# A graph layer on one core: node transfers on ScalarE, blocks of 88 and 108 columns, two third parts to a group

## The chip, the cores and the metric

One Trainium2 chip, one of its cores. The metric is the device time of one execution in microseconds; the median of several runs is given. The engines are named TensorE (PE), VectorE (DVE), ScalarE (ACT), GpSimd (POOL) and SyncE (SP); transfers are issued by SP, ACT and POOL.

## What is computed

```python
h = jnp.maximum(_layernorm(x, axis=-1), 0.0)              # x: 100000 x 32
feat_src = (h @ W2s + b2s).reshape(n, H, F)               # H = 2, F = 32
feat_dst = (h @ W2d + b2d).reshape(n, H, F)
en, ev = feat_src[src], feat_dst[dst]                     # 25000 edges, dst sorted
e = leaky_relu(en + ev, 0.2);  e = sum(e * attn, axis=-1, keepdims=True)
alpha = segment softmax of e over edges with the same dst
msg = softmax(en * r_feat * alpha, axis=-1)
g_sum = segment_sum(msg, dst, n).sum over heads
out = x + (h + g_sum) @ W1 + b1
```

## The kernel before

Two streams share the core. **Nodes:** x is taken in 13 chunks of 125 partitions by 64 rows (`xm`, three buffers, `XB`); each is normed (`node_norm`, L1026 to L1037), transposed and multiplied by W1 (`node_units`), added to x (`node_adds`, L1045) and stored to `out`. SP issues these loads and stores (`move`, L471 and L473).

**Edges:** 25000 edges lie as 128 partitions by 196 columns, one run of sorted edges to a partition. The columns form two blocks, 64 and 132 (`CA`, `CB`). For each column POOL issues one indirect gather of x rows for dst and one for src (`gather`, L521); the src rows of the last 4 columns (`SINGLE`) are fetched instead by SP, one transfer a row, with indices loaded to registers (L504, L508). The columns go in 13 groups of up to 16 (`GROUPS`, numbered from 0), each group in units of 8: layer norm of the gathered rows (`edge_norm`, L1070 to L1080), products on TensorE, then `edge_unit` (L1088 to L1092) and `edge_score` (L1099 to L1113: the score, and the maximum and shift for the softmax of messages). The first four groups are block 0 (`GA`).

When a block's scores are there, `softmax(k)` makes its sums over segments, and the last part, `third(t)` (L1191 to L1239), makes messages, the running sums over columns and the products with W1, added to `base`; POOL then scatters whole columns to `out` (L585). A third part has 8 columns in block 0 and 12 in block 1. Block 0's eight third parts run one to a group in groups 4 to 11, interleaved with the group's own work; block 1's eleven run in the tail. Rows that cross partitions are set right by `fix(0)` and, after a border step between the blocks, `fix(1)`.

All orders are written out by hand, engine by engine, with semaphores. POOL's is: all gathers; a wait until all node chunks are stored (`s_store`); then all scatters by third part, each unit behind `s_row`, with fix 0's row ahead of block 1 and fix 1's ahead of the last third part.

Of the kernel before, what the change touches and what calls it, by code (L numbers as in the profile page):

```python
# [5 lines left out]
def gnn_kernel(nc, x, src, dst, edge_attr, W1, b1, W2s, b2s, W2d, b2d, attn, out):  # L6
# [17 lines left out]
    CA = 64  # L24
# [29 lines left out]
    GA = CA // NC  # L54
    GROUPS = groups_of(0, [NC] * GA, CA) + groups_of(CA, [NC] * (CB // NC - 1) + [12, CB % NC + 4], CB)
# [13 lines left out]
    assert T3[0] <= NG - 1 - GA  # L69

    def third_with(g):

        t = g - GA
        return t if 0 <= t < T3[0] else None

    def rows_before(g):

        return FIRST3[min(max(g - GA, 0), T3[0])]

# [29 lines left out]
    with ctx:  # L109
# [46 lines left out]
        scat_idx = sb("scat_idx", [EP, C], i32)  # L156
        fix_f = sb("fix_f", [EP, 2])
# [131 lines left out]
        dst_sorted = nc.dram_tensor("dst_sorted", [EP * C, 1], i32, kind="Internal").ap()  # L289
        attr_sorted = nc.dram_tensor("attr_sorted", [EP * C, HF], fp32, kind="Internal").ap()  # L290
# [16 lines left out]
        s_single = sem("s_single")  # L307
        s_again = sem("s_again")
# [80 lines left out]
        s_closeps = sem("s_closeps")  # L389
        s_scat = sem("s_scat")  # L390
        s_softmax = sem("s_softmax")
# [54 lines left out]

        block = ctx.enter_context(nc.Block(no_gpsimd_drain=True))

        @block.sync
        def _(sp):  # L450
# [14 lines left out]
            def move(m, out_of_x):  # L465
                u, n = CHUNKS[m]
                for p0, p1 in ((0, PA), (PA, PN)):
                    here = xm[m % XB][p0:p1, 0:n * U, :]
                    there = slice(u * U, (u + n) * U)
                    if out_of_x:  # L470
                        sp.dma_start(here, x_n[p0:p1, there, :]).then_inc(s_load[m % XB], 16)  # L471
                    else:
                        sp.dma_start(out_n[p0:p1, there, :], here).then_inc(s_store[m % XB], 16)  # L473

# [12 lines left out]
            move(0, True)  # L487
            load_indices(sp, 1, dst_idx, dst, s_dst)
            load_attr(0)
            for m in range(1, XB):  # L490
                move(m, True)
            load_attr(1)
            for m in range(M):
                u, n = CHUNKS[m]
# [5 lines left out]
                if m == 0:  # L500
                    sp.wait_ge(s_sorted, 1)
                    sp.wait_ge(s_src[1], 16 * IDX_DMAS[1])
                for p in range(EP * m // M, EP * (m + 1) // M):
                    _, edges = nc.values_load_multi_w_load_instructions(  # L504
                        src_idx[p:p + 1, SINGLE0:C], engines=[mybir.EngineType.SP], min_val=0, max_val=N - 1,
                        skip_runtime_bounds_check_because="src has nodes of x")
                    for j, v in enumerate(edges):
                        sp.dma_start(ends[p:p + 1, 0, SINGLE0 + j, :], x[ds(v, 1), :]).then_inc(s_single, 16)  # L508

        @block.gpsimd  # L510
        def _(pool):
# [87 lines left out]
            pool.wait_ge(s_scat, 16 * (C + 2))  # L599

        @block.scalar
        def _(act):
# [9 lines left out]
            load_indices(act, 1, src_idx, src, s_src)  # L612
            act.wait_ge(s_const, 1)
# [40 lines left out]

            for m in range(MBEFORE):
                node_square(m)
                node_sqrt(m)
                node_relu(m)

# [31 lines left out]
            for g, (c0, n) in enumerate(GROUPS):  # L691
                m = MBEFORE + g
                t = third_with(g)
# [3 lines left out]
                nc.scalar.activation(stde[:, 0:2 * n], vare[:, 0:2 * n], ACT.Sqrt, scale=1.0 / F, bias=eps[0:EP, :]).then_inc(s_estd, 1)  # L697
                if m < M:
                    node_square(m)
                if t is not None:  # L700
                    third_exp(t)
                for i in range(len(UNITS[g])):
                    edge_relu(g, i)
                if m < M:
                    node_sqrt(m)
                for i in range(len(UNITS[g])):
                    edge_small(g, i)
                if t is not None:
# [3 lines left out]
                if m < M:  # L712
                    node_relu(m)

# [12 lines left out]
        def _(pe):  # L727
# [93 lines left out]
            for g, (c0, n_all) in enumerate(GROUPS):  # L821
# [32 lines left out]
                if third_with(g) is not None:  # L854
                    pe.wait_ge(s_base, FIRST[g + 1])
                    third(third_with(g))
# [21 lines left out]
        def _(dve):  # L878
# [215 lines left out]
            def edge_products(g):  # L1094
                c0, n = GROUPS[g]
                return er[:, c0:c0 + n, :].rearrange("p c (h f) -> p (c h) f", h=H)

            def edge_max(g):
                V.reduce_max(mxe[:, 0:H * GROUPS[g][1]], edge_products(g), AX.X).then_inc(s_mx, 1)  # L1099

            def edge_shift(g):
                rr = edge_products(g)
                dve.wait_ge(s_mx, g + 1)
                V.tensor_tensor(rr, rr, over(mxe[:, 0:H * GROUPS[g][1]]), ALU.subtract).then_inc(s_shift, 1)

            def edge_score(g):
                c0, n = GROUPS[g]
                dve.wait_ge(s_base, FIRST[g + 1])
                V.tensor_tensor(leak[:, 0:n, :], leak[:, 0:n, :],
                                attn_ps.rearrange("p (a j) -> p a j", a=1).to_broadcast([EP, n, HF]), ALU.mult).then_inc(s_watt, 1)  # L1110
                edge_max(g)
                dve.wait_ge(s_watt, g + 1)
                V.reduce_sum(score[:, :, c0:c0 + n].rearrange("p h c -> p c h"),  # L1113
                             leak[:, 0:n, :].rearrange("p c (h f) -> p c h f", h=H), AX.X).then_inc(s_score, 1)
                edge_shift(g)

            def softmax(k):
                cols, n = block_cols(k), COLS[k]
                dve.wait_ge(s_score, (GA, NG)[k])
# [58 lines left out]
                dve.wait_ge(s_shift, (GA, NG)[k])  # L1178
# [4 lines left out]
            def third(t):  # L1183
# [6 lines left out]
                e4 = e3.rearrange("p (c h) f -> p c h f", h=H)  # L1190
                V.tensor_scalar(floor[:, :, 0:n], full[:, :, cols], 1e-9, None, ALU.max).then_inc(s_floor, 1)  # L1191
# [5 lines left out]
                dve.wait_ge(s_alpha, t + 1)  # L1197
                V.tensor_tensor(e4, er[:, cols, :].rearrange("p c (h f) -> p c h f", h=H),
# [56 lines left out]
            for g in range(NG):  # L1255
                m = MBEFORE + g
                t = third_with(g)
# [5 lines left out]
                lasts = third(t) if t is not None else iter(range(4))  # L1263
# [16 lines left out]
                edge_score(g)  # L1280
# [67 lines left out]
```

## Time and profile before

| | |
|---|---|
| median of 3 runs | 748.59 us (748.52 to 748.75) |
| the profiled execution, its own time | 749.23 us |
| its span, first to last instruction | 747.6 us |
| busy: POOL, DVE, PE, ACT | 562.0, 487.7, 313.8, 183.5 us |
| POOL transfers | 196 + 192 gathers, 196 + 2 scatters |
| SP single-row transfers | 512 |

Times in rows are microseconds from the span's start; the profile's line numbers are those of the kernel before. Busy times of POOL's transfers hold the making of their descriptors, not the landing.

### The profile page before, as it was taken

How to read it: one execution, taken by the hardware profiler on the slowest of the kernel's cores; microseconds unless marked ns; L12 is line 12 of the kernel's file. 1: busy time of each engine (PE TensorE's matmuls, PEld its weight loads, DVE VectorE, ACT ScalarE, POOL GpSimd, SP SyncE). 2: the span in 40 equal slices, each digit the busy share in tenths (PEclk: the TensorE clock that was granted, in tenths of full speed). 3: DMA queues.
4: the chain of work that ended last, by engine and by line, in shares of the span. 5: the costliest groups of instructions: out<-in, count | busy, mean ns of one | idle time of the engine just before them, and what ended most of it. 6: DMA issues, size and time to landing. Idle time of an engine off the chain costs nothing.

```text
span 747.6 us, 7698 instructions
## 1 busy us (share of the span) xinstructions
PE 313.8 (42%) x1873; PEld 251.4 (34%) x1873; DVE 487.7 (65%) x751; ACT 183.5 (25%) x278; POOL 562.0 (75%) x592
## 2 busy tenths in 40 slices
PE   0055558565446464745547374554213122217100
PEld 0054346454234453544436263442101111117000
DVE  4854887867685969596876777865776656662000
ACT  0312223212142333323242424312212222220000
POOL 6777777777777777777777777777777777677777
PEclk9995698695668878686969697866555555555555
DMA  1897234134131323222131212100000000000000
GB/s 36 257 258 157 69 70 124 39 99 123 14 104 34 83 55 82 57 69 69 26 84 14 69 14 69 42 10 8 8 9 9 12 12 11 10 12 13 12 12 10
DMA packets 27331, 42.33 MB, mean 57 GB/s; under 512 B 14326, under 2 KB 23779, under 8 KB 24029
## 3 DMA queue, kind: packets, MB, share of 16 engines
q1 hardware_dynamic: 6104, 32.30, 15.1%
q0 software_dynamic: 18752, 9.00, 7.9%
q10 hardware_dynamic: 2430, 0.54, 0.3%
q8 instruction: 15, 0.25, 0.1%
q14 instruction: 30, 0.25, 0.1%
HBM read 26.39 MB, written 16.04 MB: 57 GB/s over the span
## 4 chain that ended last, share of the span: by engine, by line
POOL 73%; issue 25%; POOLq 1%; DMA 0%; SPq 0%; DVE 0%; PE 0%
POOL ends L521 48%; POOL out_dram L585 25%; POOLq L585 1%; DMA dst_ext<-in_dst_dram 0%; SPq L458 0%; POOLq L533 0%; DVE cont L898 0%; SPq L430 0%; DVE downs L900 0%; SPq L455 0%; PE ps_te L729 0%; DVE unsorted L902 0%; POOLq L534 0%; POOLq L596 0%; POOLq L582 0%
## 5 line engine op out<-in xcount | busy, mean ns | idle before, releaser
L585 POOL DMA_INDIRECT out_dram<-ends,scat_idx x196 | 191.1, 975 | 62.4 <-issue 62.1
L521 POOL DMA_INDIRECT ends<-in_x_dram,dst_idx x196 | 186.6, 952 | 59.7 <-issue 59.7
L521 POOL DMA_INDIRECT ends<-in_x_dram,src_idx x192 | 181.7, 946 | 60.4 <-issue 57.9
L775 PE MATMUL ps_te<-ident,xce 128*128 128x128 f32 x98 | 27.5, 435 | 139.4 <-DVE xce L1080 122.6
L754 PE MATMUL ps_om<-w_blocks,htm 128*125 128x128 f32 x400 | 73.3, 310 | 0.0
L775 PEld LDWEIGHTS ps_te<-ident,xce 128*128 128x128 f32 x98 | 17.5, 217 | 146.6 <-DVE xce L1080 125.0
L754 PEld LDWEIGHTS ps_om<-w_blocks,htm 128*125 128x125 f32 x400 | 62.6, 198 | 0.0
L800 PE MATMUL ps_te<-ident,ends 128*128 128x128 f32 x49 | 15.7, 394 | 96.2 <-ACT ends L683 91.6
L741 PE MATMUL ps_tm<-ident,xcm 125*128 125x125 f32 x200 | 34.3, 299 | 46.1 <-DVE xcm L1037 35.2
L1045 DVE TENSOR_TENSOR xm<-ps_om,xm 125x512 f32<-125x512 f32 x50 | 32.6, 684 | 22.7 <-PE ps_om L754 22.7
L637 ACT ACTIVATE htm<-ps_tm 128x500 f32<-128x500 f32 x50 | 29.4, 588 | 70.4 <-PE ps_tm L741 70.4
L753 PE MATMUL ps_om<-bias_parts,ones 128*125 128x128 bf16 x200 | 45.3, 227 | 1.8 <-DVE xm L1045 1.8
L1088 DVE TENSOR_TENSOR leak<-ps_s,small_s 128x512 f32<-128x512 f32 (+1 forms) x25 | 16.8, 674 | 42.4 <-ACT small_s L653 42.3
L842 PE MATMUL ps_s<-w2s_blocks,hte 128*128 128x256 f32 x98 | 44.1, 546 | 0.0
L741 PEld LDWEIGHTS ps_tm<-ident,xcm 125*128 125x128 f32 x200 | 25.4, 155 | 50.3 <-issue 22.8
L842 PE MATMUL ps_s<-w2d_blocks,hte 128*128 128x256 f32 x98 | 41.7, 518 | 0.0
L800 PEld LDWEIGHTS ps_te<-ident,ends 128*128 128x128 f32 x49 | 7.3, 190 | 100.8 <-ACT ends L683 94.6
L653 ACT ACTIVATE small_s<-ps_s 128x512 f32<-128x512 f32 (+1 forms) x25 | 14.7, 589 | 100.7 <-PE ps_s L842 100.7
L1032 DVE TENSOR_REDUCE varm<-sqm 125x64 f32<-125x2048 f32 (+1 forms) x13 | 28.6, 2203 | 8.5 <-ACT sqm L624 8.5
L807 PE MATMUL ps_b<-w_blocks,ut 128*128 128x128 f32 x98 | 27.5, 414 | 13.3 <-ACT ut L689 13.3
L624 ACT ACTIVATE sqm<-xcm 125x2048 f32<-125x2048 f32 (+1 forms) x13 | 24.0, 1844 | 34.6 <-DVE xcm L1029 34.6
L1239 DVE TENSOR_TENSOR ends<-ps_b,ends 128x256 f32<-128x256 f32 (+1 forms) x30 | 11.2, 374 | 32.0 <-PE ps_b L807 32.0
(199 smaller groups left out, 824.1 us busy)
## 6 DMA issues: line engine op xcount, KB each, us to landing
xm<-in_x_dram SPq DMA_DIRECT2D x12, 896.0 KB
out_dram<-xm SPq DMA_DIRECT2D x12, 896.0 KB
ends<-in_x_dram SPq DMA_DIRECT2D x512, 0.1 KB
er<-in_edge_attr_2x_dram SPq DMA_DIRECT2D x1, 3696.0 KB
ends<-in_x_dram,dst_idx POOLq DMA_INDIRECT x196, 2.5
out_dram<-ends,scat_idx POOLq DMA_INDIRECT x196, 2.1
ends<-in_x_dram,src_idx POOLq DMA_INDIRECT x192, 2.5
er<-in_edge_attr_2x_dram SPq DMA_DIRECT2D x1, 2048.0 KB, 10.4
```

The source lines that it names most:

```text
L521: nc.gpsimd.indirect_dma_start(ends[:, side, j, :], None, x, bass.IndirectOffsetOnAxis(ap=idx[:, j:j + 1], axis=0)).then_inc(done, 16)
L585: nc.gpsimd.indirect_dma_start(out, bass.IndirectOffsetOnAxis(ap=idx, axis=0), of, None, bounds_check=N - 1, oob_is_err=False).then_inc(s_ ...
L624: nc.scalar.activation(sqm[:, 0:n, :], xcm[:, 0:n, :], ACT.Square).then_inc(s_msq, 1)
L637: nc.scalar.activation(htm[u % 2][:], ps_tm[:, 0:4 * PN], ACT.Relu).then_inc(s_htm, 1)
L741: t = nc.tensor.transpose(ps_tm[:, g * PN:(g + 1) * PN], flat(xcm[:, a:a + G, :]), ident[0:PN, 0:PN])
L753: nc.tensor.matmul(o, ones[:, 0:PN], biased("b1"), start=True, stop=False)
L754: mm = nc.tensor.matmul(o, htm[u % 2][:, g * PN:(g + 1) * PN], w1_blocks[:], start=False, stop=True)
L775: t = nc.tensor.transpose(ps_te[:, o * EP:(o + 1) * EP], flat(xce[:, side, c + a * G:c + (a + 1) * G, :]), ident[0:EP, 0:EP])
L807: mm = nc.tensor.matmul(ps_b[0:EP, a * G * F:(a + 1) * G * F], ut[:, a * EP:(a + 1) * EP], w1_blocks[:], start=True, stop=True)
L842: mm = nc.tensor.matmul(o, rows_t[a], w[:], start=False, stop=f == len(factors) - 1)
L1032: V.reduce_sum(varm[:, 0:n], sq, AX.X).then_inc(s_mvar, 1)
L1045: V.tensor_tensor(o, ps_om[u % 2][0:PN, :], o, ALU.add).then_inc(s_done, 1)
```

## The change

It moves the node chunks' loads and stores from SP's queue to ScalarE's: the store of a chunk behind the next group's L697, the load at the group's end. SP then issues the single gathers in one row, 7 columns of them (896), with 28 indices to a load from a list that goes through memory; and after the last chunk is stored, 512 single-row scatters for block 0's first 4 columns (`STORED`), which POOL leaves out. The blocks are 88 and 108 columns; block 0 is six groups (the sixth of 8 columns), and its eleven third parts run in groups 6 to 11, up to two to a group (`EACH3`), the second behind all else. The last group has 16 columns. The score is taken unit by unit; for block 1 the maximum and shift move into the third parts. ScalarE takes a node chunk's square root ahead of the second ReLU. TensorE waits for the last sum of `base` in every group.

```diff
-    CA = 64
+    CA = 88
-    SINGLE = 4
+    SINGLE = 7
+    AT_ONCE = 4
+    STORED = 4
+    STORED_AT_ONCE = 6
...
+    EACH3 = 2
+    def thirds_with(g):
+        t = EACH3 * (g - GA)
+        return range(max(t, 0), min(max(t + EACH3, 0), T3[0]))
...
-            for m in range(M):
-                u, n = CHUNKS[m]
-                sp.wait_ge(s_done, u + n)
-                move(m, False)
-                if m + XB < M:
-                    sp.wait_ge(s_store[m % XB], 32 * (m // XB + 1))
-                    move(m + XB, True)
...
+            sp.wait_ge(s_single_idx, 32)
+            for q in range(EP // AT_ONCE):
+                n = AT_ONCE * SINGLE
+                _, nodes = nc.values_load_multi_w_load_instructions(
+                    single_idx[0:1, q * n:(q + 1) * n], engines=[mybir.EngineType.SP], min_val=0, max_val=N - 1,
...
+                    sp.dma_start(ends[p:p + 1, 0, j, :], x[ds(v, 1), :]).then_inc(s_single, 16)
...
+            for b in range(XB):
+                sp.wait_ge(s_store[b], 32 * len(range(b, M, XB)))
+            for p0 in range(0, EP, STORED_AT_ONCE):
...
+                    sp.dma_start(out[ds(v, 1), :], base[p:p + 1, j, :], bounds_check="skip_entire_dma").then_inc(s_single_scat, 16)
+            sp.wait_ge(s_single_scat, 16 * EP * STORED)
...
-                    for j in range(c0 + c, c0 + c + m):
+                    for j in range(max(c0 + c, STORED), c0 + c + m):
...
+            def node_store(m):
+                act.wait_ge(s_done, CHUNKS[m][0] + CHUNKS[m][1])
+                move(act, m, False)
+            def node_load(m):
+                act.wait_ge(s_store[m % XB], 32 * (m // XB))
+                move(act, m, True)
...
+                if m - 1 < M:
+                    node_store(m - 1)
...
+                if m - 1 + XB < M:
+                    node_load(m - 1 + XB)
...
                 for i in range(len(UNITS[g])):
                     edge_unit(g, i)
-                edge_score(g)
+                    edge_score(g, i)
                 next(lasts)
                 next(lasts)
+                for t in thirds[1:]:
+                    for _ in third(t):
+                        pass
                 adds = node_adds(m) if m < M else iter(())
```

On VectorE, the end of a group that has a third part, before: the units' L1088 to L1092, the score of the whole group, the third part's end (L1229 to L1239), two node sums (L1045), and the next group's L1070.

```order
257 L1088 TENSOR_TENSOR leak<-ps_s,small_s 128x512
258 L1090 TENSOR_TENSOR er<-ps_en,er 128x512
259 L1092 TENSOR_TENSOR ends<-ps_b,ends 128x256
260 L1109 TENSOR_TENSOR leak<-leak,ps_few 128x1024
261 L1099 TENSOR_REDUCE ps_few<-er 128x32
262 L1113 TENSOR_REDUCE score<-leak 128x16x2
263 L1104 TENSOR_TENSOR er<-er,ps_few 128x1024
264 L1229 TENSOR_TENSOR ends<-ends,ps_few 128x256
...
267 L1239 TENSOR_TENSOR ends<-ps_b,ends 128x256
268 L1045 TENSOR_TENSOR xm<-ps_om,xm 125x512 x2
269 L1070 TENSOR_REDUCE ps_few<-ends 128x32
```

The same place of the changed kernel, from the first third part's last sum (L1297, L1239 before) on: a whole second third part stands between it and the node sums (L1096, L1045 before).

```order
328 L1297 TENSOR_TENSOR ends<-ps_b,ends 128x256
329 L1247 TENSOR_SCALAR floor<-full 128x2x8
...
332 L1256 TENSOR_TENSOR ends<-er,ps_few 128x512
333 L1261 TENSOR_REDUCE esum<-ends 128x16
...
335 L1273 TENSOR_TENSOR ends<-ends,ps_few 128x512
336 L1275 TENSOR_TENSOR ends<-ends 128x8x32
...
338 L1284 SCALAR_TENSOR_TENSOR ends<-cont_f,ends 128x256
339 L1287 TENSOR_TENSOR ends<-ends,ps_few 128x256
...
341 L1292 TENSOR_TENSOR closed_sum<-closed_sum,closed_part 128x32
342 L1297 TENSOR_TENSOR ends<-ps_b,ends 128x256
343 L1096 TENSOR_TENSOR xm<-ps_om,xm 125x512 x2
344 L1121 TENSOR_REDUCE ps_few<-ends 128x32
```

The node sums have moved behind fourteen more instructions. On ScalarE, the changed kernel's group with two third parts, whole from the edge norm's square (L738, L695 before): the stores of the chunk before stand behind L740 (L697 before), the second third part's copies and exponential ahead of the node chunk's ReLUs (L668, L637 before), and the loads at the end.

```order
131 L740 ACT_TABLE_LOAD
132 L740 ACTIVATE stde<-vare,eps 128x32 [waits s_evar]
133 L468 DMA out_dram<-xm 112x2048 [waits s_done]
134 L468 DMA out_dram<-xm 13x2048
135 L655 ACTIVATE sqm<-xcm 125x2048 [waits s_mcent]
...
145 L732 ACTIVATE ut<-ps_te 128x256 [waits s_ou,s_tu]
146 L714 ACTIVATE cont_f<-cont_in 128x256 [waits s_run]
...
148 L719 ACTIVATE ends<-ends 128x512 [waits s_z]
...
150 L732 ACTIVATE ut<-ps_te 128x256 [waits s_ou,s_tu]
151 L668 ACTIVATE htm<-ps_tm 128x500 [waits s_om,s_tm] x4
152 L466 DMA xm<-in_x_dram 112x2048 [waits s_store2]
```

So the last chunk's store, for which POOL's first scatter waits, now stands behind group 11's L740 in ScalarE's queue; before it stood in SP's, behind the node sums alone.

## Rows read from the trace of the kernel before

**Rows 1.** The page: granted TensorE clock by slice, chain by line, gathers of dst.

```profile
PEclk9995698695668878686969697866555555555555
...
POOL ends L521 48%; POOL out_dram L585 25%; POOLq L585 1%; DMA dst_ext<-in_dst_dram 0%; SPq L458 0%; POOLq L533 0%; DVE cont L898 0%; SPq L430 0%; DVE downs L900 0%; SPq L455 0%; PE ps_te L729 0%; DVE unsorted L902 0%; POOLq L534 0%; POOLq L596 0%; POOLq L582 0%
...
L521 POOL DMA_INDIRECT ends<-in_x_dram,dst_idx x196 | 186.6, 952 | 59.7 <-issue 59.7
```

**Rows 2.** Timeline of POOL: first scatter, the one gap, last scatter.

```profile
490.31 1.01 POOL L585 DMA_INDIRECT out_dram<-ends,scat_idx  x1 [0.30 <-issue]
...
637.84 0.97 POOL L585 DMA_INDIRECT out_dram<-ends,scat_idx  x1 [3.00 <-issue]
...
745.05 0.97 POOL L585 DMA_INDIRECT out_dram<-ends,scat_idx  x1 [0.30 <-issue]
```

**Rows 3.** Timeline of SP: single gathers, a node store, the next load.

```profile
68.68 20.16 SPq L508 DMA_DIRECT2D ends<-in_x_dram  x36
88.89 0.77 SPq L473 DMA_DIRECT2D out_dram<-xm  x2
94.00 0.77 SPq L471 DMA_DIRECT2D xm<-in_x_dram  x2
```

**Rows 4.** Lines L504 and L533: register loads of four values and of one.

```profile
L504 SPq TENSOR_LOAD <-src_idx x128: 548/563/1460, 67.9 to 501.8; - x128
...
L533 POOLq TENSOR_LOAD <-unsorted x1: 496/496/496, 8.7 to 8.7; - x1
```

**Rows 5.** Timeline of VectorE: starts of groups 1, 2 and 3.

```profile
102.89 1.22 DVE L1070 TENSOR_REDUCE ps_few<-ends 128x32 f32<-128x1024 f32 x1
...
131.50 1.22 DVE L1070 TENSOR_REDUCE ps_few<-ends 128x32 f32<-128x1024 f32 x1
...
165.47 1.23 DVE L1070 TENSOR_REDUCE ps_few<-ends 128x32 f32<-128x1024 f32 x1 [4.24 <-DMA ends<-in_x_dram,dst_idx]
```

**Rows 6.** Timeline of VectorE: start of softmax 0, the node sums behind it.

```profile
194.01 0.47 DVE L1136 TENSOR_TENSOR_SCAN fwd<-reset,score 128x64 f32<-128x64 f32 x2
...
207.39 0.69 DVE L1045 TENSOR_TENSOR xm<-ps_om,xm 125x512 f32<-125x512 f32 x1 [5.50 <-PE ps_om L754]
209.36 0.69 DVE L1045 TENSOR_TENSOR xm<-ps_om,xm 125x512 f32<-125x512 f32 x1 [1.28 <-PE ps_om L754]
```

**Rows 7.** Timeline of VectorE: group 9, starts of groups 10 and 11.

```profile
407.61 1.23 DVE L1070 TENSOR_REDUCE ps_few<-ends 128x32 f32<-128x1024 f32 x1 [2.27 <-DMA ends<-in_x_dram,dst_idx]
...
426.30 0.56 DVE L1035 RECIPROCAL ps_few<-stdm 125x64 f32<-125x64 f32 x1 [3.91 <-ACT stdm L629]
...
429.10 0.68 DVE L1203 TENSOR_REDUCE esum<-ends 128x16 f32<-128x512 f32 x1
...
432.40 0.67 DVE L1088 TENSOR_TENSOR leak<-ps_s,small_s 128x512 f32<-128x512 f32 x1
...
437.54 0.69 DVE L1088 TENSOR_TENSOR leak<-ps_s,small_s 128x512 f32<-128x512 f32 x1 [3.54 <-ACT small_s L653]
...
442.59 1.21 DVE L1104 TENSOR_TENSOR er<-er,ps_few 128x1024 f32<-128x1024 f32 x1
...
446.30 1.22 DVE L1070 TENSOR_REDUCE ps_few<-ends 128x32 f32<-128x1024 f32 x1
...
479.10 0.95 DVE L1070 TENSOR_REDUCE ps_few<-ends 128x24 f32<-128x768 f32 x1
```

**Rows 8.** Timeline of ScalarE: the node square of group 9, L697 of group 11.

```profile
418.16 1.91 ACT L624 ACTIVATE sqm<-xcm 125x2048 f32<-125x2048 f32 x1 [1.88 <-DVE xcm L1029]
...
483.25 0.31 ACT L697 ACTIVATE stde<-vare,eps 128x24 f32<-128x24 f32 x1 [1.33 <-DVE vare L1075]
```

**Rows 9.** Timeline of VectorE: the tail's first two third parts, its last instruction.

```profile
540.35 0.42 DVE L1239 TENSOR_TENSOR ends<-ps_b,ends 128x256 f32<-128x256 f32 x1 [1.97 <-PE ps_b L807]
...
552.18 0.42 DVE L1239 TENSOR_TENSOR ends<-ps_b,ends 128x256 f32<-128x256 f32 x1 [1.98 <-PE ps_b L807]
...
694.78 0.19 DVE L1252 TENSOR_TENSOR fix_rows<-ps_tm,fix_base 128x32 f32<-128x32 f32 x1 [0.72 <-PE ps_tm L819]
```

More of the change, by code:

```diff
@@ L68, in gnn_kernel @@
     FIRST3 = [sum(len(u) for u in UNITS3[:g]) for g in range(NG3 + 1)]
[L69 to L74, printed above, removed]
+    EACH3 = 2
+    assert T3[0] <= EACH3 * (NG - 1 - GA)
+    def thirds_with(g):
+        t = EACH3 * (g - GA)
+        return range(max(t, 0), min(max(t + EACH3, 0), T3[0]))
     def rows_before(g):
-        return FIRST3[min(max(g - GA, 0), T3[0])]
+        return FIRST3[thirds_with(g).start] if g >= GA and thirds_with(g) else FIRST3[T3[0]] if g >= GA else 0
     PIECE = 2500
@@ L389, in gnn_kernel @@
         s_closeps = sem("s_closeps")
+        s_mx3 = sem("s_mx3")
+        s_shift3 = sem("s_shift3")
         s_scat = sem("s_scat")
+        s_single_scat = sem("s_single_scat")
         s_softmax = sem("s_softmax")
@@ L445, in next_of, with move @@
             return v[:, EXT0[k] + 2:EXT0[k] + 2 + COLS[k]]
+        def move(engine, m, out_of_x):
+            u, n = CHUNKS[m]
+            for p0, p1 in ((0, PA), (PA, PN)):
+                here = xm[m % XB][p0:p1, 0:n * U, :]
+                there = slice(u * U, (u + n) * U)
+                if out_of_x:
+                    engine.dma_start(here, x_n[p0:p1, there, :]).then_inc(s_load[m % XB], 16)
+                else:
+                    engine.dma_start(out_n[p0:p1, there, :], here).then_inc(s_store[m % XB], 16)
         block = ctx.enter_context(nc.Block(no_gpsimd_drain=True))
@@ L463, in _ @@
                          ).then_inc(s_border, 16)
-            def move(m, out_of_x):
-                u, n = CHUNKS[m]
[L467 to L473, printed above, removed]
             def load_attr(k):
@@ L490, in _ @@
             for m in range(1, XB):
-                move(m, True)
+                move(sp, m, True)
             load_attr(1)
-            for m in range(M):
-                u, n = CHUNKS[m]
-                sp.wait_ge(s_done, u + n)
-                move(m, False)
-                if m + XB < M:
-                    sp.wait_ge(s_store[m % XB], 32 * (m // XB + 1))
-                    move(m + XB, True)
[L500 to L508, printed above, removed]
+            sp.wait_ge(s_single_idx, 32)
@@ L853, in _ @@
                     products(ps_b, F, "b1", ((hd, w1_blocks),)).then_inc(s_b, 1)
-                if third_with(g) is not None:
-                    pe.wait_ge(s_base, FIRST[g + 1])
-                    third(third_with(g))
+                pe.wait_ge(s_base, FIRST[g + 1])
+                for t in thirds_with(g):
+                    third(t)
                 if g == GA - 1:
@@ L1106, in edge_score @@
[L1106 to L1115, printed above, removed]
+            def edge_score(g, i):
+                c, m = UNITS[g][i]
+                q = FIRST[g] + i
+                cols = slice(GROUPS[g][0] + c, GROUPS[g][0] + c + m)
+                products = er[:, cols, :].rearrange("p c (h f) -> p (c h) f", h=H)
+                largest = mxe[:, 0:H * m]
+                of = leak[:, c:c + m, :]
+                dve.wait_ge(s_leak, q + 1)
+                V.tensor_tensor(of, of, attn_ps.rearrange("p (a j) -> p a j", a=1).to_broadcast([EP, m, HF]), ALU.mult
+                                ).then_inc(s_watt, 1)
+                if g < GA:
+                    dve.wait_ge(s_er, q + 1)
+                    V.reduce_max(largest, products, AX.X).then_inc(s_mx, 1)
+                dve.wait_ge(s_watt, q + 1)
+                V.reduce_sum(score[:, :, cols].rearrange("p h c -> p c h"), of.rearrange("p c (h f) -> p c h f", h=H), AX.X
+                             ).then_inc(s_score, 1)
+                if g < GA:
+                    dve.wait_ge(s_mx, q + 1)
+                    V.tensor_tensor(products, products, over(largest), ALU.subtract).then_inc(s_shift, 1)
@@ L1262, in _ @@
                 nodes = node_norm(m) if m < M else iter(range(4))
-                lasts = third(t) if t is not None else iter(range(4))
+                lasts = third(thirds[0]) if thirds else iter(range(4))
                 for _ in range(2):
```

75 lines of the change are left out of this document (53 added, 22 removed).

## The prediction, made before the changed kernel ran

> **What bounds the kernel now.** I read the chain of waits of the page first. It is GpSimd (POOL) alone: 73% of the span is POOL at work and 25% is "issue", and the two lines in it are the gathers (L521) and the scatters (L585) [rows 1]. POOL's timeline says why. It never waits for data after the start. One gather takes 0.95 us and its issue 0.30, so 1.25 us; 198 scatters run from 490.31 to 746.02 with one gap of 3.0 us, so 1.28 us each [rows 1, 2]. A POOL transfer less is worth 1.25 or 1.28 us, as long as POOL still never waits. Two things can make it wait: ahead of the first scatter it waits until every node chunk is stored, and ahead of each scatter for the row sum of its unit. So the second reading is of VectorE, which paces the groups: its L1070 starts a group. In the first groups it waits for gathers (4.24 us at 165.47), and with a third part aboard a group takes 38.7 us (407.61 to 446.30) against 40 us of gathers (32 at 1.25) [rows 5, 7]. VectorE has 1.3 us in hand per group, no more.
>
> **The change part by part.**
>
> *Fewer POOL transfers.* 3 gathers less (3.7 us) and 4 scatters less (5.1 us): 8.8 us. Gathers then end, and a scatter could start, at 490.31 - 3.75 = 486.6. From first scatter to last end is 255.7 - 5.1 = 250.6 us, the 3.0 gap kept. If nothing waits, the span is 486.6 + 250.6 + 1.6 (last scatter's end to the span's end, as before) = 738.8. The profiled execution stands 1.6 us above its span (749.23 to 747.6) and the median of the runs 0.6 below the execution, so 1.0 is added: 739.8.
>
> *Who does that work.* SP issues 896 single gathers instead of 512. It is freed of the node moves, and of their waits. 36 of them with 9 loads of four indices took 20.16 us [rows 3]; with 0.56 us per load [rows 4] and small gaps that is 0.40 to 0.42 per transfer. 896 of them come to 360 to 376 us and 32 loads to 20 or more; begun at about 35 us they are out by about 430, and at the old 0.56 each by 537. Group 12 needs them at about 527 (below): hidden, or late by 10. Then 512 single scatters, begun when the last chunk is stored: 205 to 215 us and 22 loads of 24 values. A load of 24 isn't in the trace. One value took 0.50 and four 0.56 [rows 4]; by that slope 24 take about 1 us, in proportion to four values 3.4. I take 1, as the two rows lie on a nearly flat line: 235 us against POOL's 251 from the same start. The Trainium skill (DMA: Bandwidth & Descriptors, "Latency and other measured facts") puts the floor of such a load at about 600 ns, which the 0.50 and 0.56 us agree with.
>
> *Node moves on ScalarE.* Two issues of 0.38 us each [rows 3] after L697 and two at a group's end. ScalarE idles 1.88 us before its square there [rows 8], and at the group's end it waits for VectorE anyway: 0. If that cover were gone it would be 1.5 us a group. At the start ScalarE waits for one small transfer; group 3 could end at 194.4 and group 4's gathers land at 205.5 [rows 5], so up to 11 us of it leave no trace.
>
> *Two third parts to a group: the step that decides.* Block 0 now has 88 columns, so 11 third parts, and they can't start before group 6. Groups 0 to 5 have none and simply wait for gathers; groups 6 to 10 have two each. I walk VectorE.
>
> Group 4 starts when its gathers land: 165.5 + 32 x 1.25 = 205.5. A group without a third part takes 28.6 us (102.89 to 131.50) [rows 5], and I add 0.3 since TensorE now waits for the last sum before it starts node units: group 5 at 234.4. It has one unit of 8 columns: about 20 us (28.9 less the 5.1 from one unit's L1088 to the next, 432.40 to 437.54 [rows 7], and less 3.8 for its score and for shorter passes). The first softmax with the two node sums behind it took 16.0 us (194.01 to 210.0) [rows 6], for 88 columns 16.7. Group 6 starts at 271.1; its gathers were there at 265.
>
> A group of 6 to 10, from [rows 7] (38.7 us): minus 2.4 (max and shift of block 1, 1.21 each, moved to the tail), minus 1.3 (the score of unit 0 now runs in the 3.54 us wait for unit 1), minus 1.8 (node square root ahead of the second ReLU, out of the 3.91 us wait of L1035), plus 0.4 of smaller passes; less 1.3 for the node sums taken apart: 32.3. Then the second third part, which nothing is interleaved with: 1.4 to z, 0.7 wait for the exponential, 3.4 to the end of the scan (429.10 to 432.4), then 3.2 until TensorE's products are back (in the tail a wait of 1.97 behind 1.4 of short passes [rows 9], less a smaller copy on ScalarE) and 0.3 for the sum: 9.0. TensorE only then starts the next node chunk, so the first two node sums, which waited for nothing before, wait: in the one place where TensorE also starts them that late the sums came 5.50 us after and 1.97 apart [rows 6]. With the sum itself that is about 7.9. Together 49.2. Bounds: no wait at the node sums gives 42.6; the whole of [rows 6] gives 49.2. I take 48: near the upper row, as the situation is the same, 1.2 less because TensorE has just done the third part's products.
>
> The rule on this is the Trainium skill's (TensorE: Matmul & The Clock Gate, Part 1): the array runs at 1.2 GHz until it has been busy for a while, then at 2.4. The page's granted clock [rows 1] moves between the two levels over the gather phase and stands at 0.5 in the tail, so the trace agrees. A TensorE at the high level all through would halve some 5 us of products at the node sums, 2.5 us a group, about 12 at the end (an estimate by that page).
>
> Group 10 has a half chunk: 5.9 less, as before (38.7 against 446.30 to 479.10, 32.8) [rows 7]. Group 11 starts at 271.1 + 4 x 48 + 42.1 = 505.2, where it was 479.1. The last chunk's store is behind its L697 in ScalarE's queue: L697 ended 4.5 us after L1070 [rows 7, 8], and a store of 1 MB took 5.1 us (88.89 to 94.00) [rows 3], this half chunk about 4 (between half of that and the whole). POOL goes on at 505.2 + 4.5 + 4 + 0.3 = 514.0, having waited since 486.6: 27 us. Sum: 514.0 + 250.6 + 1.6 = 766.2 of span, **767** for the median.
>
> *Behind it.* What is late next: group 12 (16 columns now) at 527 (a group of 12 columns with one third part and no chunk, about 22 by what group 10 took), softmax 1 at about 549, block 1's third parts from 559; each takes 11.8 (540.35 to 552.18) and 1.9 for max and shift, nine of them to 683. Eleven of them ended at about 661 before, and the border step ran from there to 694.97, 34 us [rows 9]; with 88 columns for 64 about 45: fix 1 at 728. POOL needs block 1 at 514.0 + 85 x 1.28 = 623 and fix 1 at 748. Both are early, by 52 and 20 us. Max and shift thus cost nothing; without the stall POOL would need fix 1 at 720 and all of this would be 27 us earlier too.
>
> **Rivals.**
>
> *No stall: faster, 740.* The third parts would cost no more than VectorE's slack. It decides from a group of 42.6 us down, where group 11 starts by 478. For it: 42.6 is what a group takes without the waits at the node sums, and before they had none. Against: the second third part is a chain through four engines, and the waits are those of [rows 6, 9]. 12%.
>
> *Part of it.* Each us of a group is 5 us of the end; 44.3 us per group is a draw. From 43.5 to 46, 743 to 757: 17%.
>
> *SP's tail.* If a load of 24 values costs in proportion, 3.4 us, SP's scatters take 75 + 210 us from 514 and the program ends at about 802; from 1.7 us a load they pass POOL. The Trainium skill says about 200 ns per register of such loads (Runtime: NRT & Kernel Launch, "Instruction fetch mechanics"), which would be 4.8 us a load; the trace is against it here, since four values took 0.56. With transfers to memory that issue slower than 0.45 us it is the same case. 9%, with all else that ends over 777.
>
> *The stall as forecast*, 757 to 774 (46 to 49.5 us per group): 62%.
>
> **How the numbers follow.** The time is that of the likeliest. 743 to 777 leaves out the case without a stall and SP's tail, 2 in 10. A measurement tells 0.2% (1.5 us) from no change: faster than that 18% (no stall, and a third of the partial case), same 4%, slower 78%.
>
> **What would show it.** Right: POOL idle 15 to 35 us ahead of its first scatter, waiting for a node store; starts of L1121 (L1070 before) in groups 6 to 10 more than 44 us apart; node sums waiting for TensorE at each start; no gap before block 1 or the last fix; SP done before POOL. Wrong: POOL's first scatter at 487 to 490; groups at 40 us, waiting for gathers; or a span that ends with SP's transfers, its index loads over 1.7 us.

## The result, and the profile after

The changed kernel takes 772.18 us (median of 4 runs, 770.44 to 772.5) against 748.56 (748.25 to 748.75) for the kernel before: a ratio of 1.031, 95% interval 1.029 to 1.033. It is slower by 23.6 us. The profiled execution took 772.5 us, with a span of 770.8. In what follows lines carry the numbers of the changed kernel: L1121 starts a group (L1070 before), L1096 is a node sum (L1045), L1297 the sum at the end of a third part (L1239), L740 ScalarE's square root of a group (L697), L546 a gather (L521), L610 a scatter (L585).

The page first: PEclk, the chain of what ended last, then the group of scatters (busy, mean | idle before it).

```profile
PEclk9995798796867568667686666856755555555555
...
POOL 32%; DVE 30%; PE 15%; issue 14%; ACT 7%; DMA 1%; POOLq 0%; ACTq 0%; DVEq 0%
...
L610 POOL DMA_INDIRECT out_dram<-ends,scat_idx x192 | 187.7, 978 | 91.5 <-issue 91.2
```

Before, the chain was POOL and its issue alone [rows 1]. Now VectorE, TensorE and ScalarE hold half of it: up to some point the end depends on the groups, and from there on POOL. The idle time ahead of the scatters is 91.5 us for 192. At 0.3 us each and 3.0 for the one gap, as before, it would be 60. The rest is one wait, which POOL's timeline shows (start, length, [idle before]).

```profile
486.51 0.94 POOL L546 DMA_INDIRECT ends<-in_x_dram,dst_idx  x1 [0.30 <-issue]
518.14 1.17 POOL L610 DMA_INDIRECT out_dram<-ends,scat_idx  x1 [30.69 <-issue]
...
666.13 0.97 POOL L610 DMA_INDIRECT out_dram<-ends,scat_idx  x1 [2.95 <-issue]
...
752.95 0.97 POOL L610 DMA_INDIRECT out_dram<-fix_rows,fix_idx  x1 [0.30 <-issue]
...
768.29 0.97 POOL L610 DMA_INDIRECT out_dram<-ends,scat_idx  x1 [0.30 <-issue]
```

The gathers end at 487.45 and the first scatter starts at 518.14, 30.7 us later; from there POOL runs at its own pace, 252.7 us to the end of the span. "Issue" as releaser only means that the profile names none. SP waits for the same stores, and its list of waits names them (us in total, times, longest), as does the start of its first load behind them (L527, at 516.2).

```profile
SPq L524 <- DMA out_dram<-xm: 15.5, 1, 15.5
```

```profile
L510 SPq TENSOR_LOAD <-single_idx x32: 1830/1904/3959, 34.3 to 485.5; - x32
L527 SPq TENSOR_LOAD <-single_idx x22: 783/1676/1700, 516.2 to 729.9; - x22
```

Why the last store is so late is read from VectorE, in group 8 (the timeline from the end of its first third part to the start of group 9).

```profile
400.20 0.41 DVE L1297 TENSOR_TENSOR ends<-ps_b,ends 128x256 f32<-128x256 f32 x1
...
402.62 0.69 DVE L1261 TENSOR_REDUCE esum<-ends 128x16 f32<-128x512 f32 x1 [0.70 <-ACT ends L719]
...
409.19 0.42 DVE L1297 TENSOR_TENSOR ends<-ps_b,ends 128x256 f32<-128x256 f32 x1 [2.04 <-PE ps_b L858]
414.33 0.69 DVE L1096 TENSOR_TENSOR xm<-ps_om,xm 125x512 f32<-125x512 f32 x1 [4.72 <-PE ps_om L805]
417.01 0.69 DVE L1096 TENSOR_TENSOR xm<-ps_om,xm 125x512 f32<-125x512 f32 x1 [1.99 <-PE ps_om L805]
417.62 1.22 DVE L1121 TENSOR_REDUCE ps_few<-ends 128x32 f32<-128x1024 f32 x1
```

The second third part takes 9.0 us (400.62 to 409.61). Then VectorE waits 4.72 and 1.99 us for node products that TensorE starts only behind that third part. Before, the first two sums at the end of group 9 waited for nothing and stand in one row:

```profile
445.06 1.31 DVE L1045 TENSOR_TENSOR xm<-ps_om,xm 125x512 f32<-125x512 f32 x2
```

TensorE makes these products mostly at the lower of its two clock levels. From 409.6 to 417.7 the granted clock is 0.60 of full speed (1.2 GHz is 0.5, 2.4 GHz is 1), after 7.6 us in which the engine was busy for 2.4. A pair of products takes 0.73 us at first and 0.44 from 416.2 on:

```profile
415.03 0.73 PE L805 MATMUL ps_om<-w_blocks,htm 128*125 128x128 f32 x2
...
416.21 0.44 PE L805 MATMUL ps_om<-w_blocks,htm 128*125 128x128 f32 x2
```

Groups 6 to 9 take 47.9, 47.9, 47.8 and 47.8 us, read from the starts of the groups; those of 6, 10 and 11:

```profile
273.98 1.22 DVE L1121 TENSOR_REDUCE ps_few<-ends 128x32 f32<-128x1024 f32 x1
...
465.43 1.22 DVE L1121 TENSOR_REDUCE ps_few<-ends 128x32 f32<-128x1024 f32 x1
...
508.84 0.95 DVE L1121 TENSOR_REDUCE ps_few<-ends 128x24 f32<-128x768 f32 x1
```

### The profile page after: what moved, and what is told of

It reads as the page before. It is cut to its first block, busy times and chain, and to the rows that moved or that the text cites. A ratio compares the mean times of both kernels' runs of the same rounds, so it can differ in the third digit from the quotient of the medians.

```text
span 770.8 us, 10569 instructions
## 1 busy us (share of the span) xinstructions
PE 327.6 (43%) x1969; PEld 268.2 (35%) x1969; DVE 499.2 (65%) x799; ACT 192.6 (25%) x286; POOL 556.7 (72%) x585
## 4 chain that ended last, share of the span: by engine, by line
POOL 32%; DVE 30%; PE 15%; issue 14%; ACT 7%; DMA 1%; POOLq 0%; ACTq 0%; DVEq 0%
POOL ends L546 19%; POOL out_dram L610 13%; PE ps_om L805 3%; PE ps_s L893 3%; PE ps_tm L792 2%; PE ps_b L858 2%; DVE xcm L1080 2%; DVE ps_few L1077 2%; DVE xm L1096 2%; DVE ends L1256 2%; DVE ends L1284 2%; DVE esum L1261 1%; DVE xcm L1088 1%; ACT ends L719 1%; DVE xce L1123 1%
## 5 line engine op out<-in xcount | busy, mean ns | idle before, releaser
L610 POOL DMA_INDIRECT out_dram<-ends,scat_idx x192 | 187.7, 978 | 91.5 <-issue 91.2
L546 POOL DMA_INDIRECT ends<-in_x_dram,dst_idx x196 | 186.2, 950 | 59.8 <-issue 59.8
L546 POOL DMA_INDIRECT ends<-in_x_dram,src_idx x189 | 180.2, 953 | 59.7 <-issue 57.3
L805 PE MATMUL ps_om<-w_blocks,htm 128*125 128x128 f32 x400 | 84.8, 342 | 0.0
L1096 DVE TENSOR_TENSOR xm<-ps_om,xm 125x512 f32<-125x512 f32 x50 | 33.4, 686 | 68.5 <-PE ps_om L805 68.5
L805 PEld LDWEIGHTS ps_om<-w_blocks,htm 128*125 128x125 f32 x400 | 72.1, 226 | 0.0
L792 PE MATMUL ps_tm<-ident,xcm 125*128 125x125 f32 x200 | 41.0, 342 | 50.7 <-DVE xcm L1088 35.8
L668 ACT ACTIVATE htm<-ps_tm 128x500 f32<-128x500 f32 x50 | 29.4, 587 | 94.1 <-PE ps_tm L792 94.1
L792 PEld LDWEIGHTS ps_tm<-ident,xcm 125*128 125x128 f32 x200 | 30.2, 179 | 56.7 <-issue 23.4
L804 PE MATMUL ps_om<-bias_parts,ones 128*125 128x128 bf16 x200 | 48.8, 244 | 0.0
L893 PE MATMUL ps_s<-w2s_blocks,hte 128*128 128x256 f32 x98 | 39.4, 493 | 0.0
L893 PE MATMUL ps_s<-w2d_blocks,hte 128*128 128x256 f32 x98 | 37.6, 473 | 0.0
L1297 DVE TENSOR_TENSOR ends<-ps_b,ends 128x256 f32<-128x256 f32 (+1 forms) x29 | 11.1, 381 | 36.6 <-PE ps_b L858 36.6
L804 PEld LDWEIGHTS ps_om<-bias_parts,ones 128*125 128x125 bf16 x200 | 32.5, 162 | 0.0
```

Source lines behind the costliest of these rows:

```text
L546: nc.gpsimd.indirect_dma_start(ends[:, side, j, :], None, x, bass.IndirectOffsetOnAxis(ap=idx[:, j:j + 1], axis=0)).then_inc(done, 16)
L610: nc.gpsimd.indirect_dma_start(out, bass.IndirectOffsetOnAxis(ap=idx, axis=0), of, None, bounds_check=N - 1, oob_is_err=False).then_inc(s_ ...
L668: nc.scalar.activation(htm[u % 2][:], ps_tm[:, 0:4 * PN], ACT.Relu).then_inc(s_htm, 1)
L792: t = nc.tensor.transpose(ps_tm[:, g * PN:(g + 1) * PN], flat(xcm[:, a:a + G, :]), ident[0:PN, 0:PN])
L804: nc.tensor.matmul(o, ones[:, 0:PN], biased("b1"), start=True, stop=False)
L805: mm = nc.tensor.matmul(o, htm[u % 2][:, g * PN:(g + 1) * PN], w1_blocks[:], start=False, stop=True)
```

## Experiments

The theory, A: two third parts to a group make the groups longer than their gathers, the last node chunk is stored late, and POOL, alone with its queue, waits for that store and for nothing else. The rivals: B, that the node transfers lose time in ScalarE's queue; C, that SP's many transfers slow the others. All runs are compared with the kernel before on the same chip. All but e6 change the changed kernel; e6 changes e2.

**e1: node products between the two third parts**, on TensorE (below; `next` makes the first two units) and on ScalarE in the same way.

```diff
+                units = node_units(MBEFORE + g) if MBEFORE + g < M else iter(())
-                for t in thirds_with(g):
+                for i, t in enumerate(thirds_with(g)):
+                    if i:
+                        next(units, None)
                     third(t)
```

> The changed kernel with the first two node units of TensorE and ScalarE put between the two third parts of a group, so that the first two node sums need not wait. Theory A (groups 6 to 10 are too long because the second third part stands alone and TensorE's node products start behind it): the first two sums now wait under 1 us instead of 4.7 and 2.0, groups 6 to 9 take 41 to 44 us instead of 47.8 (a part of the 6.7 us may come back as waits in the second third part, whose products stand behind the node units), group 11 starts at 475 to 490 instead of 508.8, POOL's idle time before the first scatter falls from 30.7 to under 12 us, time 741 to 754 us. Theory B (node transfers on ScalarE's queue delay the chunks): nothing here touches them, time stays within 2 us of 772. Theory C (SP's 896 single gathers slow POOL, VectorE or the transfers): also 772.

745.12 us (743.02 to 745.75), ratio 0.993 (0.992 to 0.995). VectorE's timeline at the end of group 9 of e1 (L1307 is the sum of a third part, L1106 the node sums, L1131 the start of a group):

```profile
442.54 0.42 DVE L1307 TENSOR_TENSOR ends<-ps_b,ends 128x256 f32<-128x256 f32 x1 [3.98 <-PE ps_b L865]
442.88 1.27 DVE L1106 TENSOR_TENSOR xm<-ps_om,xm 125x512 f32<-125x512 f32 x2
444.07 1.22 DVE L1131 TENSOR_REDUCE ps_few<-ends 128x32 f32<-128x1024 f32 x1
```

The two sums stand in one row and wait for nothing. Of the 6.7 us, 1.9 come back in this group in the wait of L1307 (3.98 for 2.04). Groups 6 to 9 now take 42.4 us on average (274.46 to 444.07). POOL's first scatter is at 491.07, after a wait of 3.7. So the waits at the node sums were worth most of the stall. By B or C nothing should have moved; neither explains the loss.

**e2: one more node chunk ahead of the groups.** The last chunk is then stored in group 10. Groups 6 to 8 keep all their work; groups 9 and 10 lose half a chunk each, and group 0 starts later.

```diff
-    MBEFORE = 2
+    MBEFORE = 3
```

> The changed kernel with three node chunks instead of two ahead of group 0, so that the last chunk is worked on in group 9 and stored in group 10. Theory A (all of the loss is POOL waiting for the last store): group 10 starts at about 461, the store is complete at about 469, before the gathers end at 487.5; POOL idles under 3 us before its first scatter, the rest of POOL's work is unchanged at 252.7 us, time 741 to 746 us, under the kernel before. Groups 6 to 8 still take 47.8 us. Last fix at about 716 against 720 where POOL needs it, so a short wait of POOL there is possible (up to 5 us). Theory B (the transfers on ScalarE lose time themselves): the store still ends late, over 760 us. Theory C (SP's transfers slow POOL): the gathers end later than 487.5 or the scatters take over 253 us, over 750 us.

741.92 us (741.29 to 742.62), ratio 0.990 (0.989 to 0.992). ScalarE's store of the last chunk, then POOL at its first scatter:

```profile
471.61 0.77 ACTq L468 DMA_DIRECT2D out_dram<-xm  x2
```

```profile
486.76 0.94 POOL L546 DMA_INDIRECT ends<-in_x_dram,dst_idx  x1 [0.30 <-issue]
488.01 1.01 POOL L610 DMA_INDIRECT out_dram<-ends,scat_idx  x1 [0.30 <-issue]
```

No stall, and yet a group is as long as in the changed kernel (group 7, 327.43 to 375.34, is 47.9), and group 0 starts 22.6 us later (98.79 for 76.22). The long groups cost nothing by themselves; what they cost is the date of the last store. The 30 us come back whole.

**e3: blocks of 64 and 132 columns, one third part to a group**, all else as changed.

```diff
-    CA = 88
+    CA = 64
-    EACH3 = 2
+    EACH3 = 1
```

> The changed kernel with blocks of 64 and 132 columns as before and one third part to a group (8 of them in groups 4 to 11); the node moves on ScalarE, SP's 896 gathers and 512 scatters, the max and shift in block 1's third parts stay. Theory A: a group takes at most the 40 us of its gathers, POOL waits under 4 us before its first scatter, time 739 to 745 us; the last fix at about 716, just ahead of need. So the whole loss against the kernel before comes from two third parts to a group. Theories B and C: ScalarE's moves or SP's transfers cost as much here, groups over 41.5 us or gathers later than 490, time over 750 us.

741.73 us (740.82 to 742.38), ratio 0.989 (0.988 to 0.991). VectorE is again held by the gathers, and POOL goes straight on:

```profile
408.69 1.23 DVE L1121 TENSOR_REDUCE ps_few<-ends 128x32 f32<-128x1024 f32 x1 [2.31 <-DMA ends<-in_x_dram,dst_idx]
```

```profile
488.28 1.01 POOL L610 DMA_INDIRECT out_dram<-ends,scat_idx  x1 [0.62 <-issue]
```

With the node moves on ScalarE and SP's 1408 transfers kept, the kernel is 7.6 us faster than the one before. B and C are out as causes of the loss: it is that of the blocks and of the second third part, about 30 us, against a gain of 7 to 8 from the rest.

**e4: the last store by SP**, as soon as its sums are done.

```diff
+            sp.wait_ge(s_done, NU)
+            move(sp, M - 1, False)
...
-                if m - 1 < M:
+                if m - 1 < M - 1:
                     node_store(m - 1)
```

> The changed kernel with the store of the last chunk alone issued by SP as soon as its two sums are done, not by ScalarE behind its square root of group 11. Theory A (the sums themselves are late): the store starts at about 508.8 instead of 513.3, POOL's first scatter and the end are 4 to 5 us earlier, time 767 to 769 us. Theory B (the store is late mainly because it stands in ScalarE's queue): most of the 27 to 31 us of idle time goes, under 755 us. Theory C: no change, 772.

768.49 us (766.66 to 768.78), ratio 1.025 (1.023 to 1.027). The store is issued at 509.09 for 512.99, and the first scatter comes at 514.26. That is 3.9 us earlier, and 3.7 us of span: the place in ScalarE's queue was worth this and no more.

**e5: smaller index loads.** The prediction had priced a load of 24 from loads of one and four.

```diff
-    AT_ONCE = 4
+    AT_ONCE = 1
-    STORED_AT_ONCE = 6
+    STORED_AT_ONCE = 3
```

> The changed kernel with smaller index loads on SP: 7 indices at a time (128 loads) ahead of the gathers and 12 at a time (43 loads) ahead of the scatters, for 28 (32 loads, 1.90 us each) and 24 (22 loads, 1.68 us). It prices a load by its number of values. If the cost is a line through 4 values at 0.56 and 28 at 1.90 us (0.056 us a value and 0.34 for the load), 7 take 0.73 and 12 take 1.0 us; the gathers then end about 33 us later, at 531, where group 12 starts at 530.6, and the scatters end about 6 us later, at 740; time 771 to 774 us. If the cost is one of the load and hardly of its values, 7 take over 1.2 us, the gathers end after 590 and group 12 waits; its third parts and the last fix then come after 790 and the time passes 800 us. If it is in proportion, 7 take 0.5 us and nothing moves.

878.55 us (875.62 to 879.17), ratio 1.174 (1.172 to 1.176): far outside the first case. The loads (shortest, median, longest, ns), then VectorE's start of group 12 and POOL's two new waits:

```profile
L510 SPq TENSOR_LOAD <-single_idx x128: 1130/1725/3928, 33.5 to 639.1; - x128
L527 SPq TENSOR_LOAD <-single_idx x43: 746/1002/1160, 647.6 to 869.0; - x43
```

```profile
644.73 1.23 DVE L1121 TENSOR_REDUCE ps_few<-ends 128x32 f32<-128x1024 f32 x1 [115.62 <-DMA ends<-in_x_dram]
```

```profile
687.69 0.97 POOL L610 DMA_INDIRECT out_dram<-ends,scat_idx  x1 [62.70 <-DVE ends L1297]
...
843.39 0.97 POOL L610 DMA_INDIRECT out_dram<-fix_rows,fix_idx  x1 [30.80 <-DVE fix_rows L1310]
```

A load of 7 takes 1.73 us, nearly that of 28 at 1.90, though 12 take 1.00. SP's gathers end at 643.7 for 498.9 (145 us later, which makes the 128 loads 1.6 us each on average, with the 61 us of the 32 before) and group 12 waits 115.6 us for them. POOL then waits 62.7 ahead of block 1 and 30.8 ahead of the last fix, and its last scatter is done at 859.7. The span ends later still, with SP's scatters, which could start only behind its gathers: their last load starts at 869.0 and their last issue ends at 872.7. So the program does end with SP's transfers, as the prediction's rival had it, but it is the price of the gathers' loads that does it, and the changed kernel was 32 us away from it.

**e6: SP's part cut back**, on e2.

```diff
-    SINGLE = 7
+    SINGLE = 4
-    STORED = 4
+    STORED = 1
```

> The kernel of e2 (three chunks ahead, no stall, 741.9 us) with SP's single transfers cut back: 4 columns of gathers for 7, and 1 column of scatters for 4. POOL alone bounds e2, so 3 gathers at 1.25 and 3 scatters at 1.28 us come back: 7.6 us, 749 to 750 us, the time of the kernel before. If SP's traffic cost POOL something (Theory C), the difference is smaller, under 6 us. SP's loads hold 16 and 6 values here and add two points to the price by size: 1.2 and 0.68 us if it is the line of 0.056 us a value.

748.78 us (747.98 to 749.8), ratio 1.000 (0.999 to 1.001). Against e2 it is 6.9 us more for six POOL transfers, 7.6 expected; the kernel before itself differs by 0.7 us between the two chips. The whole gain of e2 and e3 over the kernel before is POOL's shorter queue. The loads of 16 took 1.23 us as the line says; those of 6 had a median of 0.99 and not 0.68.

**e7: maximum and shift of block 1 back in the groups.**

```diff
-                if g < GA:
+                if True:
                     dve.wait_ge(s_er, q + 1)
                     V.reduce_max(largest, products, AX.X).then_inc(s_mx, 1)
```

> The changed kernel with the maximum and shift of block 1 taken unit by unit in the groups, as for block 0, and not in the third parts. It measures one credit of the sum (2.4 us less in a group). By the prediction each of groups 6 to 10 grows by 2.4 us, less 0.7 where a unit's score lies in a wait of VectorE: 49.5 to 50.2 us instead of 47.8, the stall 8 to 12 us longer, time 780 to 784 us; the third parts of the tail take 11.8 us for 13.7. If it is hidden in waits, 772.

778.57 us (777.83 to 779.45), ratio 1.040 (1.038 to 1.042), 6.4 us more than the changed kernel and under the 780 to 784 expected. Groups 6 to 9 (272.76 to 470.83) take 49.5 us on average, 48.5 and 50.5 in turn: 1.7 more, not 2.4.

**e8: the node square root back behind both ReLUs.**

```diff
-                edge_relu(g, 0)
-                if m < M:
-                    node_sqrt(m)
-                for i in range(1, len(UNITS[g])):
+                for i in range(len(UNITS[g])):
                     edge_relu(g, i)
+                if m < M:
+                    node_sqrt(m)
```

> The changed kernel with ScalarE's node square root back behind both ReLUs of the group. It measures another credit of the sum (1.8 us less in a group). By the prediction groups 6 to 10 take 49.6 us each and the time is 780 to 782 us; if the wait of VectorE there (2.1 us now ahead of its reciprocal) only moves to the next unit, under 775 us.

788.13 us (785.83 to 790.42), ratio 1.054 (1.052 to 1.055), above both cases that were expected. Group 8 of e8 on VectorE, and the same places of the changed kernel:

```profile
373.24 1.22 DVE L1120 TENSOR_REDUCE ps_few<-ends 128x32 f32<-128x1024 f32 x1
...
391.91 0.56 DVE L1085 RECIPROCAL ps_few<-stdm 125x64 f32<-125x64 f32 x1 [3.91 <-ACT stdm L660]
...
403.27 0.69 DVE L1138 TENSOR_TENSOR leak<-ps_s,small_s 128x512 f32<-128x512 f32 x1 [2.34 <-ACT small_s L684]
...
424.45 1.22 DVE L1120 TENSOR_REDUCE ps_few<-ends 128x32 f32<-128x1024 f32 x1
```

```profile
386.65 0.56 DVE L1086 RECIPROCAL ps_few<-stdm 125x64 f32<-125x64 f32 x1 [2.11 <-ACT stdm L660]
...
396.34 0.69 DVE L1139 TENSOR_TENSOR leak<-ps_s,small_s 128x512 f32<-128x512 f32 x1 [0.68 <-ACT small_s L684]
```

A group takes 51.2 us, 3.4 more than the changed kernel's, where 1.8 was expected. The wait at the reciprocal grows by 1.80, as worked out; the wait for the second unit grows by 1.66 besides. The trace shows where that comes from. TensorE's products for the second unit, in the changed kernel and then in e8:

```profile
393.57 0.27 PE L891 MATMUL ps_s<-bias_parts,ones 128*128 128x256 bf16 x1 [2.35 <-DVE leak L1139]
393.67 0.60 PE L893 MATMUL ps_s<-w2s_blocks,hte 128*128 128x256 f32 x2
```

```profile
398.82 0.37 PE L890 MATMUL ps_s<-bias_parts,ones 128*128 128x256 bf16 x1 [4.29 <-DVE leak L1138]
398.99 1.06 PE L892 MATMUL ps_s<-w2s_blocks,hte 128*128 128x256 f32 x2
```

The longer wait of VectorE makes TensorE idle 4.29 us for 2.35, and the products behind that pause run slower: a pair takes 1.06 us for 0.60. The granted clock is 0.84 from 392.8 to 403.3, where it was 1.00 from 389.5 to 396.3: part of the stretch is at 1.2 GHz, where all of it was at 2.4. The products for the small scores last 3.8 us for 2.1, which is the 1.66.

**e9: the repairs of e1, e2 and e4 together.**

> The three repairs together on the changed kernel: three chunks ahead of group 0, the first two node units between a group's third parts, and the last store on SP. Each of the first two alone takes the stall away. If POOL's own work is then the bound (gathers to 487, 250.6 us of scatters), they do not add: 740 to 743 us, though the last fix comes 15 to 20 us earlier than in e2. If VectorE's tail had still been the bound in e2, it falls by more, to 725 to 735 us.

760.41 us (759.69 to 763.88), ratio 1.016 (1.013 to 1.018): worse than each of e1 and e2 alone, and than the kernel before. SP's timeline and POOL's:

```profile
495.09 2.27 SPq L515 DMA_DIRECT2D ends<-in_x_dram  x6
497.40 0.36 SPq L519 DMA_DIRECT2D scat_single<-scat_idx  x1
498.87 0.23 SPq L521 DMA_DIRECT2D single_idx<-scat_single  x1
501.07 0.77 SPq L468 DMA_DIRECT2D out_dram<-xm  x2
```

```profile
506.21 1.01 POOL L612 DMA_INDIRECT out_dram<-ends,scat_idx  x1 [19.11 <-issue]
```

The last chunk's sums are done at 443.4 here. In SP's queue its store stands behind the gathers until 501. The edit that was worth 4 us while the sums were late costs 20 as soon as they are early (against e11, below).

**e10: loads of eight.** To tell whether a short load is dear, or an odd one.

```diff
-            for q in range(EP // AT_ONCE):
-                n = AT_ONCE * SINGLE
+            for q in range(EP * SINGLE // 8):
+                n = 8
```

> The changed kernel with 8 indices to a load of the gathers' list (112 loads) for 28. In e5 a load of 7 took 1.19 us every fourth time and 1.72 us else. If it is the place that makes them dear (every load that does not begin on a multiple of four values, or does not hold a multiple of four), a load of 8 costs about 0.78 us, 112 of them 87 us against 61 now: the gathers end at about 525, group 12 is not late, time 770 to 774 us. If the price is that of a short load as such, it is 1.2 to 1.8 us again, 134 us or more: the gathers end after 570 and the time passes 800 us.

771.91 us (770.77 to 773.03), ratio 1.029 (1.027 to 1.031). The loads:

```profile
L510 SPq TENSOR_LOAD <-single_idx x112: 694/782/2681, 33.3 to 525.7; - x112
```

Eight take 0.78 us, less than half of what seven took. The gathers end at 529.7, 31 us later than with 28 to a load (26 expected), just as group 12 starts, and the time doesn't move.

**e11: e9 without SP's store.**

> e9 without its third edit: three chunks ahead of group 0 and the first two node units between a group's third parts; the last store is ScalarE's again. In e9 that store stood in SP's queue behind the 896 gathers until 501.7 and POOL waited 17 us for it, though its sums were done at about 443. If that wait was all that made e9 slower than e1 and e2, POOL's first scatter is at 488 again and the time is 740 to 743 us, the same as e2; the last fix is done at about 696, 28 us ahead of POOL, which then is the only bound. If the two edits disturb each other, over 745 us.

740.76 us (740.06 to 741.16), ratio 0.989 (0.988 to 0.991). POOL's first scatter, and the scatter of the last fix's row:

```profile
486.73 1.01 POOL L610 DMA_INDIRECT out_dram<-ends,scat_idx  x1 [0.30 <-issue]
...
720.49 0.97 POOL L610 DMA_INDIRECT out_dram<-fix_rows,fix_idx  x1 [0.30 <-issue]
```

e9 took 19.7 us longer on the same chip, with SP's store as the only difference. The last fix is done at 697.3, 23 us ahead of POOL. So the wait of e9 was SP's queue alone, and what is left is POOL's own work: e11, e2 and e3 differ by 1.2 us, from runs on different chips. All three beat both kernels.

## Why the prediction was right

The forecast was 767 us in 743 to 777; 772.2 came, by the mechanism that was forecast. Its steps:

- **Fewer POOL transfers, 8.8 us.** Right: e2 and e3 stand at 741.9 and 741.7 us where the sum gave 739.8 without a stall, and e6 gives the difference back.
- **The second third part, 9.0 us.** It took 9.0. **The node sums, 7.9.** They took 8.1 with their two waits (409.61 to 417.70); the rows that the 7.9 was read from add up to 8.1 as well, at nearly the same granted clock (0.64 from 201.9 to 210.0 of the kernel before, 0.60 here). e1 removes the waits and arrives at 42.4 where the lower bound was 42.6, but two misses cancel in that: the rest of the group is shorter than forecast, and up to 1.9 us come back at L1307.
- **The rest of a group, 32.3.** It took 30.7 (47.8 less 9.0 and 8.1). One credit was mis-sized: the square root ahead of the ReLU was put at 1.8 us and is worth 3.4 (e8), as it also keeps TensorE's pause short. Another was 2.4 and is 1.7 (e7). Together they make 0.9 of the 1.6; the other 0.7 was not traced. The sum of the terms was 49.2, and 1.2 was then taken off by judgement, which made 48 against 47.8: the total is nearer than its terms deserve, by luck. At 5 us of the end for each us of a group, the 43.5 us of the second rival give 744.5 and not 743.
- **Group starts.** Group 6 was put at 271.1 and starts at 273.98: group 4 starts 1.7 us late, at 207.19, and groups 4 and 5 are 0.7 and 0.5 longer. Groups 6 to 10 were put at 4 x 48 + 42.1 and took 4 x 47.86 + 43.4, so group 11 starts 3.6 us later than forecast.
- **ScalarE's queue, 4.5 us, and 4 for the landing.** e4 gives 3.9 for the first. The store was issued at 512.99 and complete when SP went on at 516.16, 3.2 us. POOL's first scatter follows 2.0 us later, where 0.3 was counted: this term was missed. In all the stall is 30.7 us for 27.
- **Node moves on ScalarE, 0, and max and shift in the tail, 0.** e3 keeps both and loses nothing. The last fix was ready at 728.4 (728 forecast) and wanted at 752.95. Here too misses cancel: group 12 started at 530.6 for 527, and what follows took 3.2 us less than counted.
- **SP.** Here two terms failed. A load of 24 was put at 1 us, on a line through one and four values, and took 1.68; the 28 took 1.90, 61 us in all, where 20 or more had been counted. And a gather cost 0.45 us and not 0.40 to 0.42: 896 of them took 404 us (34.3 to 498.9, less the loads) for 376 at most. So the gathers were out at 498.9 and not by 430, 41 us for the loads and 28 for the transfers. For the scatters the two misses cancel: 512 of them with 22 loads took 217.5 us (516.2 to 733.7) for 235, so each cost 0.35 us and not 0.40 to 0.42. The case in proportion (3.4) was wrong too. The prediction called the 0.50 and 0.56 us of [rows 4] in agreement with the Trainium skill's floor of about 600 ns (DMA: Bandwidth & Descriptors, "Latency and other measured facts"); both lie under it, the 0.50 us by 0.1, and the measurement decides. The Trainium skill's 200 ns per register (Runtime: NRT & Kernel Launch, "Instruction fetch mechanics") is stated for registers loaded from HBM. For these loads from SBUF it holds for no multiple of four (28 in 1.90 us are 0.07 each); the sevens of e5 come near it, at 1.73 us or 0.25 each. The forecast dismissed it on four values alone.

The rival "SP's tail" was given 9% and was closer to happening than that, in another place: SP's gathers were out 32 us ahead of group 12, and e5 shows what their passing it costs. Of TensorE's clock the trace shows that the node products ran mostly at the lower level, and e8 what a fall costs at another place; a group with the higher level all through was not tried.

## What to carry to other kernels

When one engine is the bound and waits at a single gate, ask which piece of work opens the gate and when it is due. Once the slack is used up, work put ahead of that piece costs its full length, and the cheapest repair is to start the piece one turn earlier (e2), not to make every turn shorter. A queue position is worth what stands ahead of it at that time: work out an edit again for the kernel it is combined with (e4 against e9). Price an operation at the size at which it will run, and look for where the next deadline lies even on the engine that seems to have slack.

## What the runs showed of the hardware

- An index load from SBUF to SP's registers takes 0.56 us for 4 values [rows 4], 0.78 for 8, 1.00 for 12, 1.23 for 16, 1.68 for 24, 1.90 for 28: 0.34 us and 0.22 for each four. Loads of 7, of which three in four begin off a multiple of four values, took 1.73 us (median) and 1.13 at the least; loads of 6 from 0.71 to 1.55.
- Where POOL waits 19 us or more for the stores of node chunks (the changed kernel, e4, e7, e8, e9), its first scatter starts 1.9 to 2.0 us after SP's first load behind the same stores (516.16 to 518.14). It is not the length of the wait: in e5 waits of 62.7 and 30.8 us for VectorE end 0.80 us after VectorE's work (842.60 to 843.39). In an unbroken row a scatter follows in 0.3. What makes up the 2 us was not tried.
- POOL's scatters have one gap of 3.0 us [rows 2] (3.7 in e10), and it stands ahead of the 114th scatter in every kernel here. It goes by the count and not by time: in e5, where POOL waits in between, it comes 209.5 us after the first scatter and not 148. What it is was not tried.
- A pause of TensorE has a price behind it: with 4.29 us of idle time for 2.35, the products that follow fall to the lower clock level and take 1.06 us a pair for 0.60 (e8).
